# The first groups of a graph-convolution kernel cut again: 1, 2, 3 and 3 chunks, with their order written out

**Profile.** The page is one execution under the profiler, slowest core; times in us unless marked ns, Lnnn a source line. Parts: engine busy times, 40 slices in busy tenths (PEclk is TensorE's granted clock), DMA queues, the critical chain, the costliest instruction groups (busy, mean ns, idle before and its releaser), DMA issues.

```text
span 758.4 us, 21983 instructions
## 1 busy us (share of the span) xinstructions
PE 591.7 (78%) x9504; PEld 555.6 (73%) x9504; DVE 600.8 (79%) x1436; ACT 423.1 (56%) x770; POOL 179.4 (24%) x181
## 2 busy tenths in 40 slices
PE   0443557757658655477799999999999999999797
PEld 0343557657548645467799999999999999999343
DVE  9999999999999999787999999999984211111386
ACT  4997179788888411356588888888877100000000
POOL 1100000020000000477767677666200000000500
PEclk9998679789788885699899999999999999999899
DMA  8000000000000000245465566555100899998376
GB/s 129 2 1 1 1 1 1 1 4 3 1 3 2 2 0 1 66 115 160 136 212 196 195 201 216 205 195 192 63 3 3 287 374 357 362 318 268 107 296 284
DMA packets 55336, 94.15 MB, mean 124 GB/s; under 512 B 20953, under 2 KB 42131, under 8 KB 55236
## 3 DMA queue, kind: packets, MB, share of 16 engines
q1 hardware_dynamic: 40532, 74.28, 27.8%
q0 software_dynamic: 5216, 9.91, 6.0%
q10 hardware_dynamic: 9488, 8.52, 3.5%
HBM read 48.50 MB, written 44.18 MB: 122 GB/s over the span
## 4 chain that ended last, share of the span: by engine, by line
PE 53%; DVE 37%; ACT 3%; issue 2%; POOL 2%; DMA 2%; SPq 0%; DVEq 0%; POOLq 0%
PE pp L1439 17%; PE pp L1457 13%; PE psY L1457 13%; DVE arena L970 13%; DVE arena L971 12%; PE pp L1558 6%; DVE arena L957 3%; POOL arena L664 2%; ACT arena L721 2%; PE pp L1375 1%; DVE arena L965 1%; DMA arena<-ordered_keys,window 1%; DVE arena L966 1%; PE psX L1426 1%; DVE arena L968 1%
## 5 line engine op out<-in xcount | busy, mean ns | idle before, releaser
L664 POOL DMA_INDIRECT arena<-ordered_keys,window x147 | 158.2, 1076 | 213.7 <-DMA ordered_keys<-arena 146.1
L1439 PE MATMUL pp<-arena 128*128 128x128 fp8e4 (+1 forms) x2401 | 188.1, 220 | 8.3 <-DVE arena L1149 8.3
L798 ACT ACTIVATE arena<-pp 128x512 uint16<-128x512 f32 x308 | 171.8, 585 | 40.2 <-PE pp L1439 38.1
L721 ACT ACTIVATE arena<-arena,neg_word 128x780 fp8e4<-128x780 bf16 (+1 forms) x200 | 170.1, 943 | 0.0
L1439 PEld LDWEIGHTS pp<-arena 128*128 128x128 fp8e4 (+1 forms) x2401 | 147.1, 97 | 8.9 <-issue 5.8
L1457 PE MATMUL psY<-arena 128*128 128x96 bf16 x2401 | 149.6, 206 | 3.8 <-ACT y_s L782 2.0
L1457 PEld LDWEIGHTS psY<-arena 128*128 128x128 fp8e4 x2401 | 122.2, 97 | 4.5 <-ACT arena L798 4.2
L1148 DVE TENSOR_SCALAR arena<-arena 128x384 int32<-128x384 int32 (+5 forms) x224 | 111.6, 499 | 8.0 <-PE pp L1439 7.9
L970 DVE TENSOR_TENSOR arena<-arena 128x832 f32<-128x832 f32 (+4 forms) x121 | 107.5, 889 | 3.0 <-ACT arena L744 0.2
L971 DVE TENSOR_TENSOR arena<-arena 128x832 f32<-128x832 f32 (+4 forms) x121 | 107.0, 884 | 0.0
L1457 PE MATMUL pp<-arena 128*128 128x96 bf16 x2401 | 102.4, 206 | 2.1 <-issue 2.1
(11 more groups left out here) (205 smaller groups left out, 519.2 us busy)
## 6 DMA issues: line engine op xcount, KB each, us to landing
arena<-adjacency_spill SPq DMA_DIRECT2D x144, 196.0 KB, 3.9
adjacency_spill<-arena SPq DMA_DIRECT2D x24, 768.0 KB
adjacency_spill<-arena SPq DMA_DIRECT2D x8, 832.0 KB
out_dram<-arena SPq DMA_DIRECT2D x12, 512.0 KB, 2.6
out_dram<-arena ACTq DMA_DIRECT2D x8, 512.0 KB, 2.9
arena<-in_L_rec_fc_b_dram SPq DMA_DIRECT2D x7, 392.0 KB, 9.1
arena<-ordered_keys,window POOLq DMA_INDIRECT x147
adjacency_spill<-arena SPq DMA_DIRECT2D x6, 384.0 KB
```

The lines of the kernel that those rows point to most:

```text
L664: nc.gpsimd.indirect_dma_start(gath[:, k, q, :], None, ordered, bass.IndirectOffsetOnAxis(ap=window[:, q, d:d + 1], axis=0)).then_inc(gat[ ...
L721: ins = nc.scalar.activation(cols8[n % BUFS][:, 4 * u:4 * u + 4, 0:c1 - c0], high4[:, :, c0:c1], ACT.Sign, bias=neg_word[:, u:u + 1], satu ...
L798: nc.scalar.mul(adj16[g % SLOTS][:, m0 * P:m1 * P], bank(gp)[:, 0:(m1 - m0) * P], PAIR_SCALE).then_inc(evicted, 1)
L1439: ins = MM(bank(gp)[:, (n - n0) // 2 * P:((n - n0) // 2 + 1) * P], src_hot(h, n - a), dst_hot(h, n - a), start=n % 2 == 0, stop=n % 2 == 1 ...
```

**Timings so far.**

| What | us |
| --- | --- |
| median of 3 runs | 764.99 |
| the profiled execution's own time | 760.25 |
| its span, first to last instruction | 758.4 |
| TensorE matmul busy | 591.7 (78%) |
| VectorE busy | 600.8 (79%) |
| ScalarE busy | 423.1 (56%) |
| GpSimd busy | 179.4 (24%) |
| mean granted TensorE clock | 0.914 of full |

**Task.**

```python
def gcn_conv(x, W, b, src, dst, n):
    h = x @ W
    # self-loops added; deg = in-degree; dis = deg ** -0.5
    msgs = h[s] * (dis[s] * dis[d])[:, None]
    return jax.ops.segment_sum(msgs, d, num_segments=n) + b
g = jax.nn.relu(gcn_conv(service_emb, W1, b1, src, dst, NUM_SERVICES))
g = gcn_conv(g, W2, b2, src, dst, NUM_SERVICES)
ctx = g[context_idx].reshape(512, -1)
return jnp.concatenate([user_emb[user_idx], ctx], axis=1) @ fc_W + fc_b
```

**Modification.** The groups become 1, 2, 3, 3 chunks and then ten of 4, where they were 1, 2, 2 and eleven of 4. There are still 14 groups, and the first four still hold 9 chunks between them. Pairs of groups 2 and 3 become 19 each (13 and 25 before). Further:

- ScalarE waits for the gathers of group 0 one by one (semaphores `first_in`), each ahead of its own activation; the others wait for three as before.
- TensorE picks all chunks of the next group at one place: after pair 4, 8, 6, 6, 6 of groups 0 to 4. From group 5 on as before.
- `relative_at` becomes a table for groups 0 to 4 that also lets a chunk be made relative three places later or in another group (two chunks of group 3 in group 1).
- VectorE's order for groups 0 to 4 is written out: both halves of one-hots of group 1 stand together, `post_sum(0)` and `post_split(0)` behind them, masks and fields of group 2 after that, and so on; `set_bad()` stands behind the one-hots of group 5.
- The run-ups are 12 ahead of group 1 and 12 ahead of group 2; those ahead of group 3 go.
- `scale_of` goes by chunk, `neg_low` by 13 blocks of four chunks, `ring_at` counts without group 0, and the reload's parts are rounded up to 4 bytes (1580 bytes a partition in 3-chunk groups; 1568 and 1600 in the others, as before).

```diff
-SIZES = [1, 2, 2] + [GC] * 11
+SIZES = [1, 2, 3, 3] + [GC] * 10
-AHEAD_OF = {1: 12, 3: 6}
+AHEAD_OF = {1: 12, 2: 12}
...
-    return n, len([k for k in range(g % 2, g, 2) if dd >= chunks_of(g) - chunks_of(k)])
+    return n, len([k for k in range(2 - g % 2, g, 2) if dd >= chunks_of(g) - chunks_of(k)])
-def scale_of(g):
-    return 2.0 ** (86 - (first_chunk(g) >> 23 - K_DCH))
+def scale_of(d):
+    return 2.0 ** (86 - (d >> 23 - K_DCH))
...
+PICKS_AFTER = (4, 8, 6, 6, 6)
 def picks_at(g, k):
-    if g < 2:
-        return range(chunks_of(g + 1)) if k == (2, 0)[g] else ()
-    first = 4 if g == 2 else 2
-    return range(k - first, k - first + 1) if 0 <= k - first < chunks_of(g + 1) else ()
+    if g < len(PICKS_AFTER):
+        return range(chunks_of(g + 1)) if k == PICKS_AFTER[g] else ()
+    return range(k - 2, k - 1) if 0 <= k - 2 < chunks_of(g + 1) else ()
-def relative_at(g):
-    return ((4, 5), (3, 6, 10, 12), (4, 7, 10, 12))[g] if g < 3 else (5, 8, 11, 14)
+RELATIVE_AT = {0: {6: (2, 0)}, 1: {0: (2, 1), 4: (2, 2), 8: (3, 0), 11: (3, 1)},
+               2: {2: (3, 2), 5: (4, 0), 8: (4, 1), 12: (4, 2), 16: (4, 3)},
+               3: {3: (5, 0), 7: (5, 1), 12: (5, 2), 16: (5, 3)},
+               4: {2: (6, 0), 5: (6, 1), 9: (6, 2), 13: (6, 3)}}
+def relative_at(g, k):
+    if g in RELATIVE_AT:
+        return RELATIVE_AT[g].get(k)
+    return (g + 2, (5, 8, 11, 14).index(k)) if g + 2 < NG and k in (5, 8, 11, 14) else None
...
-                    part = -(-bytes_of(ORDER[i]) // loads_of(ORDER[i]))
+                    part = -(-bytes_of(ORDER[i]) // (4 * loads_of(ORDER[i]))) * 4
...
-                            bass.IndirectOffsetOnAxis(ap=window[:, q, d:d + 1], axis=0)).then_inc(gat[k], 16)
+                            bass.IndirectOffsetOnAxis(ap=window[:, q, d:d + 1], axis=0)).then_inc(gat[k] if g else first_in[q], 16)
...
-                act.wait_ge(gat[k], 16 * NQ2 * (used + 1))
+                if g:
+                    act.wait_ge(gat[k], 16 * NQ2 * (used + 1))
                 for q in range(NQ2):
+                    if not g:
+                        act.wait_ge(first_in[q], 16)
...
-            for g in range(NG):
+            one_hots(1, 0)
+            one_hots(1, 1)
+            post_sum(0)
+            post_split(0)
+            group_masks(2)
+            group_fields(2)
+
+            one_hots(2, 0)
+            one_hots(2, 1)
+            group_masks(3)
+            post_sum(1)
+            group_fields(3)
+
+            one_hots(3, 0)
+            post_split(1)
+            one_hots(3, 1)
+            group_masks(4)
+            post_sum(2)
+            group_fields(4)
+
+            one_hots(4, 0)
+            one_hots(4, 1)
+            group_masks(5)
+            post_split(2)
+            group_fields(5)
+
+            one_hots(5, 0)
+            group_masks(6)
+            post_sum(3)
+            post_split(3)
+            one_hots(5, 1)
+            set_bad()
+            group_fields(6)
+            post_sum(4)
+            for g in range(5, NG):
```

More of the change, by code:

```diff
@@ L416, in gcn_kernel @@
         gat = [sem(f"gat{k}") for k in range(RING)]
+        first_in = [sem(f"first_in{q}") for q in range(NQ2)]
         low_set = sem("low_set")
@@ L761, in _ @@
             act.wait_ge(low_set, 1)
-            for g in range(NG):
-                d, w = first_chunk(g), chunks_of(g)
-                ins = nc.scalar.mul(neg_low[:, :, d:d + w], low_key[:, :, d:d + w], -scale_of(g))
+            for d in range(0, NH, GC):
+                w = min(GC, NH - d)
+                ins = nc.scalar.mul(neg_low[:, :, d:d + w], low_key[:, :, d:d + w], -scale_of(d))
             ins.then_inc(low_set, 1)
@@ L771, in relative @@
                 k, used = ring_at(g, dd)
-                act.wait_ge(gat[k], 16 * NQ2 * (used + 1))
+                if g:
+                    act.wait_ge(gat[k], 16 * NQ2 * (used + 1))
                 for q in range(NQ2):
-                    ins = nc.scalar.activation(gath[:, k, q, :], gath[:, k, q, :], ACT.Identity, bias=neg_low[:, q, d:d + 1], scale=scale_of(g))
+                    if not g:
+                        act.wait_ge(first_in[q], 16)
+                    ins = nc.scalar.activation(gath[:, k, q, :], gath[:, k, q, :], ACT.Identity, bias=neg_low[:, q, d:d + 1], scale=scale_of(d))
                 ins.then_inc(clipped, 1)
@@ L800, in _ @@
                         set_y(g - 1)
-                    if g + 2 < NG and k in relative_at(g):
-                        relative(g + 2, relative_at(g).index(k))
+                    if relative_at(g, k):
+                        relative(*relative_at(g, k))
             set_y(NG - 1)
@@ L1199, in _ @@
             group_fields(1)
-            for g in range(NG):
+            one_hots(1, 0)
[29 more added lines that the diff above has]
+            for g in range(5, NG):
                 if g + 1 < NG:
                     one_hots(g + 1, 0)
-                if g + 2 < NG and g != 1:
+                if g + 2 < NG:
                     group_masks(g + 2)
-                if g:
-                    post_split(g - 1)
+                post_split(g - 1)
                 if g + 1 < NG:
                     one_hots(g + 1, 1)
-                if g == 1:
-                    group_masks(g + 2)
                 if g + 2 < NG:
```

2 lines of the change are left out of this document (removed).

**Estimate beforehand.** Matmuls bound the kernel except in groups 0 to 3, where VectorE's chain stalls TensorE. Following VectorE's list, group 4 starts 6.8 us sooner, other terms counting 0: 764.99 - 6.8 = 758.2 us, range 754.5 to 763.0.

**Effect.** The kernel now needs 0.89% less time.

The changed kernel took 756.23 us (median of 4 runs, 754.81 to 757.06) beside 765.26 for the kernel before in the same session (4 runs, 762.52 to 767.32): a ratio of 0.9911, 95% interval [0.9882, 0.994]. Two repeats of it, each with more runs of before beside it, gave 0.9909 [0.9874, 0.9944] and 0.9928 [0.991, 0.9947]. So it is faster by 0.7 to 0.9%, 5.5 to 7 us by the ratios. The forecast was 758.2, 6.8 us under the median of 764.99 then known. The profiled execution took 756.2 us, span 754.4, right at its median.

The account below looks back on a forecast made before the run.

Parts of the forecast that it names:

- The range: Forecast time of the changed kernel between 754.5 and 763.0 us, around a likeliest 758.2.
- the side: Whole kernel faster by over 0.5%, given a chance of 0.72.
- VectorE's list: VectorE's steps set each early group's start; three-chunk fields, first and second half taken midway at 3.94, 4.22, 4.39 us.
- Rival 2: Groups 2 and 3: three-chunk VectorE steps cost nearly what four-chunk ones do; gain 3.9 us, 761.1 us, chance 0.25 x.
- Start of group 4: TensorE starts group 4 at 382.6 instead of 389.42, after waiting 2.35 us: 6.8 us sooner.
- Waits by gather: Group 0: VectorE gets it about 0.6 us sooner, but the gain dies at group 1's last gather.
- Picks "cost nothing": Picks after pair 6 of groups 2, 3 and 4 come ahead of the fields needing them, costing nothing.
- "GpSimd issues the same gathers in the same queue.": GpSimd's gather queue, listed among what else is moved, is unchanged; no cost was assigned.
- Rival 1: Clock falls ahead of group 2 after its 2.6 us wait; gain 5.0 us, 760.0 us, chance 0.25.
- Rivals 3 and 4: Group 2 wholly at half clock, 768.8 us, chance 0.05; picks or ScalarE delaying fields 3 us each, 764, chance 0.07.

Follow-up runs that it names:

- one wait: Changed kernel with one wait for all three gathers of group 0 instead of waits by gather: 760.57 us, 0.997; repeated, 759.5 us, 0.9954.
- relative later: Changed kernel with ScalarE's relative activations of groups 5 and 6 two to three pairs later: 757.11 us, 0.9922.

**Why the prediction was right, and where it was not.**

**The number.** 6.8 us forecast; 5.5 to 9.0 measured against before in the three sessions. The range and the side hold. Part of that is luck. The same sum put the profiled execution at 753.45, and three of them took 756.2, 757.09 and 756.72; trace against trace, 2.5 to 4.0 us of the 6.8 reached the second layer.

**VectorE's list.** Right. Fields, first and second half of three chunks were taken at 3.94, 4.22 and 4.39; they took 3.97 and 4.02, 3.79 and 3.94, 4.15 and 4.12. Rival 2 is out.

**Start of group 4.** Forecast 75.5 behind the transposes, or 6.8 sooner; it was 75.9 and 76.7 in the two repeats, 6.4 and 5.6 sooner than the first trace of before, and 78.5 in the first trace, where the clock fell. Waits of 2.5 and 2.4 stand ahead of groups 1 and 2 (2.6 was forecast for group 2) and none ahead of group 3. This is the mechanism, and up to group 4 it is as forecast.

**Waits by gather.** They bring TensorE's group 0 0.4 to 0.7 us: it starts 16.8 behind the transposes, for 17.2 to 17.5 with one wait. They die at group 1, as the step said, since that starts no sooner. But the step ended there, and the timed runs of the kernel with one wait say that about 2 us hang on this edit by another way.

**Picks "cost nothing".** Wrong for group 5: TensorE reached them and stood 0.64 us for masks(5) in the first trace (0.51 and nothing in the repeats), which VectorE has behind the second half of group 4's one-hots. VectorE's timeline in the first trace shows the other two, for the picks of groups 2 and 3, and between them a wait for ScalarE's step of group 3's last chunk, which the prediction had not seen:

```profile
344.80 0.31 DVE L1133 COPY arena<-psX 128x147 f32<-128x147 f32 x1 [2.00 <-PE psX L1469]
357.66 0.76 DVE L1125 TENSOR_SCALAR arena<-arena 128x1152 uint16<-128x1152 f32 x1 [0.95 <-ACT arena L788]
360.28 0.31 DVE L1133 COPY arena<-psX 128x147 f32<-128x147 f32 x1 [0.54 <-PE psX L1469]
```

2.00 us where 0.85 was forecast, then 0.54 and 0.95 where nothing was: 2.6 us on VectorE's list, in the execution whose TensorE was slowed. In both repeats the first of them is 1.48 and the other two are missing, so most of it is the clock's and 0.6 us the forecast's own.

**"GpSimd issues the same gathers in the same queue."** This is the step that failed. The queue is the same, but TensorE passes it. It was costed at nothing with no cover named; the cover was TensorE's own stops. Full groups of 20.05 us leave room for 16.4 us of gathers, and two three-chunk groups of 15.05 do not. The pace and the waits behind it are read from the traces; that a faster GpSimd would give the time back is inferred. Group 4, taken at 20.05, took 21.35, 22.34 and 22.72. TensorE's idle time in it ahead of late evictions was 0.17, 1.30 and 1.80 us: in the repeats this is the larger part of the loss, in the first trace the 0.64 for masks(5) is. At the second layer, 2.5, 3.4 and 3.7 us are left of the forecast's 6.8.

**Rival 1.** Its event came, in the first trace and not in the repeats, with the same waits. Its condition, that the length of the wait decides, was wrong: 2.89 us had left the clock full before, 2.44 did not in one execution, and 2.42 and 2.52 did in another. Two edits of the changed kernel (one wait, relative later) also took group 2 at a granted clock of 0.90, behind 2.42 and 2.41 us. The Trainium skill (TensorE: Matmul & The Clock Gate, section "HAM oscillation — how this bites in real kernels") says that gaps between bursts bring the half rate back again and again; the first trace agrees, the repeats show that it need not. Its price was also not what the rival said: the execution with the fall was 2.5 us behind the second repeat at group 4 (0.3 of them from group 3, at full clock in both) and 1.2 behind it at group 5, probably since the gathers hold the faster TensorE there anyway.

**Rivals 3 and 4.** In the changed kernel half clock lasted at most 3.4 us in a group. Picks held the fields for 2.00 and 0.54 us, not for 3 each. (Rival 3's own sum is off by 0.5 us: 11.6 lost less the 7.3 of gain and cover puts group 4 4.3 us later, at 769.3, for the 3.8 and 768.8 given.)

**What does not add up.** The profiles put before and changed 2.5 to 4.0 us apart at the second layer and 0.3 to 4.1 us apart by profiled times, less than the timed runs do. The two profiled executions of before, 760.25 and 757.35 us, lie under its usual 763 (the second is the lowest of its 12 runs), those of the changed kernel, 756.2, 757.09 and 756.72, near its median (the last is the lowest of its 6 runs). So the forecast's number came out right although part of its gain was given back in group 4, and before loses in most executions something that its two traces hold less of. GpSimd's long issues, which come in some executions and not in others, could do that; it is not shown.

No kernel here beat the changed one by more than the noise.

**What to carry to other kernels.**

When a stall goes, ask of each queue that was idle beside it, or just fast enough, what its pace is: count its items per unit of the bound engine's work (here 12 gathers x 1.36 us against 15.05), also where the change leaves that queue as it is. An engine that both waits for such a queue and serves the bound engine in order (ScalarE with the relative activations ahead of evictions) passes the lateness on. Before you write run-ups, count what they take against the idle time they are to fill: 46 in place of 6 were 3.1 us too long. And two profiled executions of a kernel that scatters by 10 us are not its time: take gains from timed runs and mechanisms from repeats.

**What the runs showed of the hardware.**

- **GpSimd's indirect DMAs.** One issue takes 0.94 us and the next begins 0.30 later: a pace of 1.24 us with little else going on and 1.36 on average beside busy engines. The Trainium skill (DMA: Bandwidth & Descriptors, section "SWDGE vs HWDGE vs iDMA") says that for DMAs issued from GpSimd a core computes the descriptors in software; a pace that no earlier release quickens fits that. Now and then one issue takes 2 to 6 us (1.83 to 3.25 at gather 9 or 10 in most traces, 5.44, 5.28 and 3.12 once each in the first groups, and about 4.0 once behind gather 78 in nine of the fourteen). In the first groups of the changed kernel the longest go into the time: with 5.44 and 5.28 group 5 started at 105.0 and 103.2, for 98.7 to 99.8. The later ones cost nothing: the full groups beside them took 20.05. The cause wasn't found.
- **The clock is not settled by the wait's length.** The same 2.5 us wait at the same place was followed by the 1.2 GHz level in one execution and not in others of the same kernel. Ahead of group 2, 2.44, 2.42 and 2.41 us were followed by it, and 2.44, 2.42, 2.42 and 2.36 in four other executions were not. Where it fell in the changed kernel, groups 1 and 2 were 1.2 and 0.9 us longer.
- **Work at full clock is free of noise.** Every full group behind group 4 but the last took 20.05 us in every one of the traces; what scatters among the groups of the first layer is groups 0 to 4.
